# The last weighted-sum group of an attention unit at the end of the next unit's first step, and its output copy behind the fourth exponential

### Which function is being tuned?

```python
# x is (4, 1024, 128) f32, 16 heads of 8 channels
x = x + 0.5 * ffn(layernorm(x))       # silu(x Wg) * (x Wu), then Wd; 384 hidden
x = x + attn(layernorm(x))            # the part that the change touches
x = x + 0.5 * ffn(layernorm(x))

def attn(x, qkv_w, qkv_b, out_w, out_b):
    q, k, v = ...                                              # per head, 8 channels
    scores = jnp.einsum('bnhd,bmhd->bhnm', q, k) / jnp.sqrt(8)
    attn = jax.nn.softmax(scores, axis=-1)
    out = jnp.einsum('bhnm,bmhd->bnhd', attn, v)
    return jnp.einsum('bne,fe->bnf', out, out_w) + out_b
```

### Which lines change?

Where the last group stands, and where the copy stands.

In every unit but the first, all of the last weighted sum of the unit before was issued between the two pairs of the first step; now it is issued at the end of that step. ScalarE copies it out behind the fourth exponential of that step instead of behind the second. (The last unit had both already: there `pv_whole` is called at the end of the step, and the copy stood at (0, 3).) The reciprocal of the gathered sums on VectorE moves by one step.

```diff
-INVERT_STEP = 4
+INVERT_STEP = 5
@@ scalar engine, unit(): after each exponential
-                        if u > 0 and (s, k) == ((0, 3) if u == LAST else (0, 1)):
+                        if u > 0 and (s, k) == (0, 3):
                             copy_o(u - 1)
@@ tensor engine, pv_behind(u, g, c, s, part)
                 if s > 0:
                     pv(u, g, c, s - 1, part)
                 elif u == 0:
                     fill(BLK // 2)
-                elif part == 0:
+                elif part == 1:
                     pv_whole(u, s)
```

### What did one profiled run look like?

The page is one execution under the profiler, slowest core; times in us unless marked ns, Lnnn a source line. Parts: engine busy times, 40 slices in busy tenths (PEclk is TensorE's granted clock), DMA queues, the critical chain, the costliest instruction groups (busy, mean ns, idle before and its releaser), DMA issues.

```text
span 825.5 us, 17415 instructions
## 1 busy us (share of the span) xinstructions
PE 814.7 (99%) x7024; PEld 345.9 (42%) x7024; DVE 720.9 (87%) x888; ACT 630.5 (76%) x1156; POOL 104.1 (13%) x198
## 2 busy tenths in 40 slices
PE   7999999999999999999999999999999999999998
PEld 5665553333333333333333333333333333344666
DVE  4667789999999999999999999999999999955453
ACT  2342338998988898989988998999899888987231
POOL 4765420000000110000001100000011000003100
PEclk9999999999999999999999999999999999999999
DMA  5226231212212220202031302021312110001111
GB/s 155 71 68 215 93 136 56 52 43 52 46 37 56 69 72 25 66 16 67 15 81 44 82 15 67 19 63 32 79 50 73 43 40 15 16 28 44 41 39 39
DMA packets 29037, 47.95 MB, mean 58 GB/s; under 512 B 9613, under 2 KB 15757, under 8 KB 26909
## 3 DMA queue, kind: packets, MB, share of 16 engines
q1 hardware_dynamic: 28956, 46.84, 20.3%
HBM read 24.77 MB, written 21.76 MB: 56 GB/s over the span
## 4 chain that ended last, share of the span: by engine, by line
PE 92%; ACT 5%; DVE 1%; POOL 1%; DMA 1%; issue 0%; SPq 0%; DVEq 0%; POOLq 0%
PE ps_a L955 35%; PE ps_o L984 34%; PE ps_o L852 5%; PE ps_a L839 3%; PE ps_a L843 2%; PE ps_b L839 2%; ACT probs L586 2%; PE ps_b L843 2%; ACT o_sb L573 2%; PE ps_b L971 2%; PE ps_a L872 1%; PE ps_m L835 1%; PE ps_m L971 1%; PE ps_a L1051 1%; PE ps_o L877 1%; DMA wi<-wd_t 1%
## 5 line engine op out<-in xcount | busy, mean ns | idle before, releaser
L672 DVE TENSOR_REDUCE nmax<-ps_a 128x1 f32<-128x1024 f32 x512 | 612.1, 1220 | 17.0 <-PE ps_a L955 15.5
L586 ACT ACTIVATE probs<-ps_b 128x512 f32<-128x512 f32 x672 | 382.2, 598 | 41.2 <-PE ps_b L971 7.6
L955 PE MATMUL ps_a<-k_stack,q_stack 33*128 33x512 f32 x1024 | 364.7, 441 | 0.2 <-DVE hid L648 0.2
L984 PE MATMUL ps_o<-probs,v_all 128*9 128x256 f32 x4096 | 309.4, 381 | 0.6 <-ACT probs L586 0.6
L971 PE MATMUL ps_b<-q_stack,k_stack 35*128 35x512 f32 x672 | 270.4, 444 | 1.5
L955 PEld LDWEIGHTS ps_a<-k_stack,q_stack 33*128 33x128 f32 x1024 | 152.5, 184 | 211.4 <-DVE nmax L672 183.4
L586 ACT ACTIVATE probs<-ps_m 128x512 f32<-128x512 f32 x336 | 200.9, 598 | 19.5 <-PE ps_m L971 2.0
L971 PE MATMUL ps_m<-q_stack,k_stack 35*128 35x512 f32 x336 | 149.4, 445 | 0.8
L984 PEld LDWEIGHTS ps_o<-probs,v_all 128*9 128x9 f32 x4096 | 64.9, 88 | 179.0 <-ACT probs L586 90.6
L971 PEld LDWEIGHTS ps_b<-q_stack,k_stack 35*128 35x128 f32 x672 | 111.5, 184 | 11.1 <-ACT probs L586 10.2
L506 POOL CAST m_halves<-nmax 128x16 fp32r<-128x16 f32 x32 | 6.3, 198 | 528.1 <-DVE nmax L672 528.0
(11 more groups left out here) (76 smaller groups left out, 411.2 us busy)
## 6 DMA issues: line engine op xcount, KB each, us to landing
q_stack<-q_halves_scratch SPq DMA_DIRECT2D x64, 128.0 KB
k_stack<-k_halves_scratch SPq DMA_DIRECT2D x64, 128.0 KB
outputs_scratch<-o_sb SPq DMA_DIRECT2D x32, 256.0 KB, 2.1
k_halves_scratch<-parts SPq DMA_DIRECT2D x9, 512.0 KB, 3.8
q_halves_scratch<-parts SPq DMA_DIRECT2D x14, 256.0 KB, 2.5
gathered<-outputs_scratch SPq DMA_DIRECT2D x8, 256.0 KB, 3.6
gathered<-inverse_sums_scratch SPq DMA_DIRECT2D x8, 256.0 KB, 3.3
out<-x SPq DMA_DIRECT2D x7, 256.0 KB, 2.3
```

The source lines that it names most:

```text
L586: act.activation(probs[:, s % 2, h, :], score_banks[scores[u, s, k][0]], ACT.Exp, scale=SCALE_QK).then_inc(exp_done, 1)
L672: dve.tensor_reduce(nmax[:, half, j, a, t:t + 1], (bank or ps_a[j])[:, :, :], AX.XY, ALU.max, negate=True).then_inc(max_done, 1)
L955: mm = pe.matmul((bank or ps_a[j])[:, kh, :], q_stack[rows, c, half, a, q0:q0 + P], k_stack[rows, c, a, kh * 512:(kh + 1) * 512], start=Tr ...
L984: mm = pe.matmul(ps_o[VW * h:VW * h + DH + 1, cols], v_all[:, g // BG * KT + s, g % BG * GH + h, :], probs[:, s % 2, h, cols], start=(s == ...
```

### How fast was the old version?

| what | value |
|---|---|
| time, median of 3 runs | 827.16 us (826.92 to 827.41) |
| the profiled execution's own time | 827.3 us |
| its span | 825.5 us |
| PE (TensorE matmul) busy | 814.7 us, 99% |
| DVE (VectorE) busy | 720.9 us, 87% |
| ACT (ScalarE) busy | 630.5 us, 76% |
| TensorE clock granted | 1.0 |

### What happened to the run time?

Change in run time: +0.28%.

| | before | changed |
|---|---|---|
| time, median | 827.12 us (10 runs) | 829.42 us (10 runs, 829.11 to 829.73) |
| ratio, 95% interval | | 1.0028 (1.0020 to 1.0036) |
| span of the profiled execution | 825.5 us | 827.6 us |
| DVE busy | 720.9 us | 722.6 us |
| ACT busy | 630.5 us | 630.2 us |

What follows compares the result with a forecast made beforehand. TensorE was taken to bound attention; its stall at a unit's start would fall from 0.34 to about 0.23 us, 0.11 us at each of 30 starts, 3.3 us in all, giving 823.9 us, between 820.5 and 828.3.

Steps and rivals of the forecast that it cites:

- What paces attention: Attention's tiles: TensorE bounds at 1.21 us a tile against VectorE's 1.19; a unit's start costs about 0.3 us more.
- What ended the stall before: Unit's start, old order: TensorE stalls about 0.34 us; a B score waits for the third exponential to free its bank.
- What the new order gains: Unit's start: TensorE's stall falls from 0.34 to about 0.23 us, 0.11 us at each of 30 starts, 3.3 us.
- its wait for the reduction: Second pair of scores in a unit's first step: waits perhaps 0.05 to 0.1 us for VectorE's reduction.
- the next weighted sum waits for that, some 0.15 us: New unit's first weighted sum: waits some 0.15 us on TensorE for ScalarE's four exponentials and copy, done at 402.3.
- Moving the reciprocal should cost nothing: Reciprocal of the sums on VectorE, moved by a step: no cost, since it stays one small operation.
- VectorE's idle 0.42 us: VectorE's idle time at a unit's start: 0.42 us, said to nearly go, but not the bound.
- The rival that the prediction named: Copy directly ahead of the weighted sum: if 0.3 us later, stall 0.5 us, time 832 us; slower overall had 0.17.

### Why was the prediction wrong?

It forecast 823.9 us, 3.3 us less than before; measured were 829.42 against 827.12 us, 2.3 us more and outside the range.

1. **What paces attention: right.** TensorE was said to set 1.21 us a tile, with about 0.3 us more at a unit's start. In both traces the steady tiles take 1.21 us. The profile's chain moved to VectorE (55% of the span after the change), but with the output copy cut to half its width, and nothing else, the kernel took 823.28 us: VectorE had the same work and the time fell by 6.1 us. With one of VectorE's sixteen reductions in a unit cut to half, 0.53 us less work, the kernel took 828.77 us, only 0.65 us less. Where two engines run at 1.19 and 1.21 us a tile, the chain's share says little about which one binds.

2. **What ended the stall before: wrong.** The prediction took it to be a B score that waits for the third exponential's bank. That score, at 2.92 us from the unit's first pair, would have let the weighted sum start near 3.25 us. It started at 3.408, behind the fourth exponential's end at 3.356. The weighted sum needs all four exponentials of a step and the copy, so from the unit's first exponential on it waits for all of ScalarE's five instructions, whatever their order. When the last weighted sum was issued in two halves, as in every other step, and the copy put behind the third exponential, ScalarE idled for 0.33 us ahead of the copy, the fourth exponential came last, and the kernel took 835.9 us.

3. **What the new order gains: it hardly gains.** The last weighted sum of the unit before (the group) ends 0.96 us later, and the two exponentials that now run ahead of the copy fill just that time, 2 x 0.48 us. ScalarE waits some 0.27 us for the group in either order, and its last instruction ends at 3.324 us instead of 3.356: 0.032 us less. The prediction had the copy end at 402.3 us in the timeline, which is 3.30 us from the first pair's start at 399.00. That was near, but in part by luck: it had the exponentials 0.55 us apart and the copy directly behind the fourth. They stand 0.48 to 0.49 us apart, and the copy waited for the group, which ended at 2.669 us where the prediction had 2.50. The group was late because the second pair, which started at 0.835 us, about where the prediction had it with its wait for the reduction, then took 0.78 us up to the group instead of 0.66. That mattered less than its size says: with that reduction cut to half the pair came 0.26 us earlier and the weighted sum 0.008 us, since the pair's last score then waited for a bank.

4. **The step that failed by size and sign: "the next weighted sum waits for that, some 0.15 us".** It let the weighted sum start when the copy ends, at 3.30 us. It started at 3.468, of which 0.144 us lie between the copy's end and the first matmul. The sum had no term for that delay. With the copy cut to half, where the wait for it is gone, the same weighted sum started at 3.263, so the wait cost 0.205 us and not 0.15. Before, the weighted sum followed its exponential by 0.053 us. This is **the main cause of the measured loss**: 0.091 us more from the awaited end to the matmul, less the 0.032 us gained on ScalarE, is 0.06 us at each of 30 starts, 1.8 us. With the 0.6 us of the reciprocal (below) that makes 2.4 us, and 2.3 were measured. The records of TensorE's queue show what it is (start or end in us, ns, what; the same unit's start in both kernels):

```
# before
244.202   51  EVENT_SEMAPHORE  the wait for the copy, over early (copy ended 243.657)
244.646       the fourth exponential ends on ScalarE
244.696   87  LDWEIGHTS        carries the wait for the exponentials
244.698       first matmul of the weighted sum
# changed
244.648       the copy ends on ScalarE
244.685   51  EVENT_SEMAPHORE  the wait for the copy
244.761   87  LDWEIGHTS        carries the wait for the exponentials, over long ago
244.792       first matmul of the weighted sum
```

   Two waits ahead of one matmul become an event of its own and a wait that the weight load carries. If the event's wait ends last, the event and the load behind it come one after the other: 76 ns from event to load, and 31 ns to the matmul. The Trainium skill, "Perfetto Trace Analysis", section "Identifying Dependency Chains", says that an instruction that waits on several engines may get EventSemaphore instructions with the further waits ahead of it. This case's traces agree, with one event of 51 ns there. Swapping the two waits alone brought the changed kernel to 826.74 us and took the kernel before to 829.85 us: 2.7 us off and 2.8 us on, from nothing but which of the waits stands in the load. With the cheaper wait the new order is level with the kernel before (ratio 0.9995, 0.9986 to 1.0004).

5. **"Moving the reciprocal should cost nothing": wrong, 0.6 us.** In the new order the second pair of a unit has no weighted sum ahead of it and depends directly on the reduction before. VectorE, which ends the units with a reciprocal late, had 0.42 us of pause there before. Now its lateness, about 0.12 us left from a reciprocal one step later, goes through to TensorE: six units take 19.87 to 19.88 us instead of 19.77. With the reciprocal put back a step the kernel took 828.46 us, and the trace shows 0.63 us less over the loop. The prediction also had VectorE's idle 0.42 us nearly go; it stayed, as two pauses of 0.24 and 0.20 us.

6. **The rival that the prediction named** was the copy directly ahead of the weighted sum, late by 0.3 us, with 832 us. Its place was right, its cause was not said, and its size was too large: the weighted sum came 0.17 us behind the forecast start, the copy itself 0.02 us. That is 5.0 us over 30 starts; with the 0.6 us of the reciprocal, 823.9 + 5.6 = 829.5 us.

The copy's move is worth nothing alone. With the copy late and the group left where it was, a unit took 20.19 us, 0.48 us more than before, as far as the clock was whole. The group's move alone was not run.

### What carries over to other kernels?

When an instruction needs several results of one engine, count that engine's whole run of work and its idle time up to the last of them: another order only pays if the idle time shrinks. And where a matmul has two waits, write them so that the one that ends last is the one that the instruction itself carries (here the one written first in the source); it was worth 0.09 us each time, and 2.7 us in this kernel. Operations that make an engine late belong ahead of a place where it has a pause, and a change that fills the pause must look for them.

### What did the runs show of the hardware that was not expected?

- The wait in an event of its own cost 0.091 to 0.092 us more than the one in the weight load, whether it was for a copy or for an exponential: the weighted sum came 0.144 us behind the awaited end, against 0.052 to 0.053 us.
- With the copy late alone, the granted clock fell from 1.0 to 0.5 (2.4 to 1.2 GHz) between 260 and 270 us of the trace and stayed there for the rest of attention, in which PE counted as busy 99% of the time. Ahead of the fall PE was busy 19.44 of each 20 us in the stretches read. The kernel with the copy behind the third exponential had 19.46 of 20 us busy and kept its clock (its stretch from 220 to 240 us: us, busy us of PE, PEld, DVE, ACT and POOL, granted clock, share of DMA, GB/s):

```profile
220.00:240.00 20.00, 19.46 (x195) 6.66 (x194) 19.34 (x18) 17.86 (x34) 0.42 (x2) 1.00 0.29 69
```

  The longest stretch of a unit without a matmul was 0.56 us in the one (full clock) and 0.54 us in the other. What told the two apart isn't settled here; of the two executions with the copy late alone, the longer, 1224.78 us, had a mean clock of 0.616 against 0.655.
